# Rounding of a quantised weight moved to GpSimd, one spectra copy split in two, one small scaling moved, and all engine orders rewritten, in an eight-core transformer block kernel

### What is the reference?

```python
x = x + autocorrelation(layernorm(x), ctx, ctx)          # spectra, top 9 lags, softmax of them
x = x + layernorm(x) @ quantize8(L0_ffn_weight).T + bias # the quantised layer
x = x + attention(layernorm(x), ctx; 32 heads, 8 kv)     # layer 1, with biases
x = x + low_rank_experts(layernorm(x))
x = x + group_attention(layernorm(x), ctx)
x = x + permuted_head_ffn(layernorm(x))
x = x + attention(layernorm(x), ctx; rope, causal)       # layer 3
x = x + nf4_ffn(layernorm(x), w1, w2, w3)                # weights rounded to 16 codes per block of 64

def quantize8(w):
    scale = max(abs(w)) / 127
    return clip(round(w / scale), -127, 127) * scale
```

### Which lines change?

The three operations that round and clip the 8-bit weight go from VectorE's `weight_maximum` thread to a new GpSimd thread `quantized`; VectorE keeps the reciprocal and signals it, and TensorE waits for a seventh signal in place of the sixth. The copy of the context spectra on ScalarE becomes two copies of two banks each; TensorE signals after the second and the fourth spectrum and after each of the two spectra of `xn`, and VectorE's product of two banks becomes two of one bank. The scaling of the key bias moves on ScalarE from the head of the `correlation` thread into the `keys_values` thread. The orders of all five engines are new strings.

```diff
 VECTOR_ORDER = (
-    "c1 s2 c3 w2 c2 w1 s1 w1 c1 w1 s1 w1 s1 c2 s1 c1 w1 s4 c2 s1 c1 s8 c1 s1 c1 s4 c1 s2 ...
+    "c1 s2 c3 w2 c2 w1 s1 w1 s1 w1 s1 c1 s3 c2 s1 c1 s6 c2 s1 c1 s9 c1 s4 c1 s2 c1 s2 ...
 GPSIMD_ORDER = (
-    "n2 c1 s11 n1 s1 c2 s3 c2 s8 n1 s3 c1 s3 n1 s11 n1 s11 n1 s11 n1 s9 k2 s4 ...
+    "c1 n2 s11 n1 w2 s2 w2 c2 s5 c1 n1 s3 c1 s4 c1 s4 n1 s10 n1 s17 n1 s11 n1 s11 n1 s7 c1 k2 ...
 SCALAR_ORDER = (
-    "s3 c2 p2 s1 k2 c1 s2 c1 s1 k1 s1 k1 c1 k1 s7 k1 c1 s3 p1 ...
+    "s2 p2 s2 c1 s1 c2 s1 k2 s1 c1 s2 k1 s4 c1 s2 k1 p1 k1 s1 t1 ...
...
@@ gpsimd
+            def quantized():
+                yield
+                yield
+                pool.wait_ge(w8_max, 6)
+                pool.tensor_scalar(w8, w8, w8_inv[:], ROUND, ALU.mult, ALU.add).then_inc(w8_step, 1)
+                yield
+                pool.wait_ge(w8_step, 1)
+                pool.tensor_scalar(w8, w8, ROUND, 127.0, ALU.subtract, ALU.min).then_inc(w8_step, 1)
+                yield
+                pool.wait_ge(w8_step, 2)
+                pool.tensor_scalar(w8, w8, -127.0, None, ALU.max).then_inc(w8_max, 1)
@@ tensor, correlation
                 for n, name in enumerate(("va", "vb", "voa", "vob")):
                     i = mm(bank(n), mat(name), ctx[:])
-                i.then_inc(a_spec, 1)
+                    if n % 2:
+                        i.then_inc(a_spec, 1)
                 yield 2
                 pe.wait_ge(s_xn, 1)
-                mm(bank(4), mat("qa"), xn[:])
+                mm(bank(4), mat("qa"), xn[:]).then_inc(a_q, 1)
                 mm(bank(5), mat("qb"), xn[:]).then_inc(a_q, 1)
                 yield 4
-                pe.wait_ge(a_prod, 1)
+                pe.wait_ge(a_prod, 2)
...
@@ tensor, quantized
-                pe.wait_ge(w8_max, 6)
+                pe.wait_ge(w8_max, 7)
@@ scalar, correlation
-                yield 0.1
-                act.wait_ge(in_attn, 16 * 4)
-                act.activation(bk[:], bk[:], ACT.Copy, scale=scale).then_inc(bk_scaled, 1)
                 yield 0.2
                 act.wait_ge(a_spec, 1)
-                act.copy(spec, ps[:, 0:4]).then_inc(a_spec_kept, 1)
+                act.copy(spec[:, 0:2], ps[:, 0:2]).then_inc(a_spec_kept, 1)
+                yield 5
+                act.wait_ge(a_spec, 2)
+                act.copy(spec[:, 2:4], ps[:, 2:4]).then_inc(a_spec_kept, 1)
...
@@ scalar, keys_values
                 yield
+                yield
+                act.wait_ge(in_attn, 16 * 4)
+                act.activation(bk[:], bk[:], ACT.Copy, scale=scale).then_inc(bk_scaled, 1)
@@ vector, correlation
                 yield 3
-                dve.wait_ge(a_q, 1)
                 dve.wait_ge(a_spec_kept, 1)
-                dve.tensor_tensor(tw[:, 0:2], ps[:, 4:6], spec[:, 0:2], ALU.mult).then_inc(a_prod, 1)
+                for n in (0, 1):
+                    dve.wait_ge(a_q, n + 1)
+                    dve.tensor_tensor(tw[:, n], bank(4 + n), spec[:, n], ALU.mult).then_inc(a_prod, 1)
@@ vector, weight_maximum
                 dve.wait_ge(w8_max, 5)
-                dve.reciprocal(w8_inv[:], w8_scale[:])
-                dve.drain()
-                dve.tensor_scalar(w8, w8, w8_inv[:], ROUND, ALU.mult, ALU.add)
-                yield
-                dve.drain()
-                dve.tensor_scalar(w8, w8, ROUND, 127.0, ALU.subtract, ALU.min)
-                yield
-                dve.drain()
-                dve.tensor_scalar(w8, w8, -127.0, None, ALU.max).then_inc(w8_max, 1)
+                dve.reciprocal(w8_inv[:], w8_scale[:]).then_inc(w8_max, 1)
```

More of the change, by code:

```diff
@@ L188 @@
 SYNC_ORDER = (
-    "i12 k5 o2 i1 o1 k1 q3 k1 q1 k1 q1 l2 q1 l2 k1 l2 o1 i2 l1 k1 q1 i2 l1 k1 i1 l1 q1 l1 o1 l1 q1 l1 o2 l6 q1 l3 o1 l4 o1 k1 l4 k1 q1 o1 k4 q1 o1 q2 o1 q2 "
-    "o1 q1 o4 "
+    "i13 k2 i2 k1 q2 k1 o3 k1 q1 i2 k3 q1 l2 q1 i1 l4 q1 o1 l2 q1 k1 q1 l3 q1 o2 l2 k1 l1 q1 o1 l2 k1 l2 o1 k1 l8 o1 l3 k1 q1 k1 o1 k1 o1 q1 k2 q3 o1 q1 o1 "
+    "q1 o4 "
 )
 TENSOR_ORDER = (
-    "c3 k3 w2 c1 w1 c2 k2 c2 k1 c2 t1 c2 k1 c3 t1 k1 c6 t1 c1 k1 c1 t1 c6 t1 c2 t1 c2 t1 c4 t1 c5 t1 k1 c3 t1 c4 k1 t1 k1 t1 c3 t1 c1 k1 c3 t1 c1 k1 c2 t1 "
-    "c1 k1 c1 t1 c3 t2 k1 c4 t1 c1 t1 k1 c20 t1 c10 t1 c3 t1 c1 t4 c1 t1 c1 t1 c1 t1 c1 t2 c2 t2 c1 "
+    "c3 w2 k2 w1 c3 k1 c2 k1 t1 k1 c1 t1 c1 k1 c2 k1 c1 t1 c2 k1 c1 t1 c8 t1 c5 t1 c1 t1 c2 k1 c2 t1 c4 k1 t1 c2 t1 c8 t1 c1 t1 k1 c4 t1 k1 c2 t1 c2 k1 c2 "
+    "t1 c1 k1 c1 t1 c1 t2 k1 c4 k1 t1 c3 k1 t1 c9 t1 c9 t1 c12 t1 c4 t4 c1 t1 c1 t1 c1 t1 c1 t2 c1 t2 c2 "
 )
 SCALAR_ORDER = (
[5 rows of a table removed]
[5 rows of a table added]
 )
 VECTOR_ORDER = (
[4 rows of a table removed]
[3 rows of a table added]
 )
 GPSIMD_ORDER = (
-    "n2 c1 s11 n1 s1 c2 s3 c2 s8 n1 s3 c1 s3 n1 s11 n1 s11 n1 s11 n1 s9 k2 s4 n1 s5 c2 s2 k1 s2 k1 s4 n1 s1 c3 k1 s4 c1 n1 s7 k1 s4 c1 s2 n1 s3 c1 k1 s6 c1 "
-    "s5 c1 n1 s6 c1 s4 k1 s2 n1 c1 s6 c1 s2 n1 s5 c1 s7 k1 n1 c1 s11 n1 s1 c1 s12 n1 s12 "
+    "c1 n2 s11 n1 w2 s2 w2 c2 s5 c1 n1 s3 c1 s4 c1 s4 n1 s10 n1 s17 n1 s11 n1 s11 n1 s7 c1 k2 s2 c1 s2 k1 n1 s7 c2 s1 k1 s1 c1 s1 c1 n1 s2 k1 s9 c1 n1 k1 s4 "
+    "c1 s1 k1 s4 c1 s3 n1 s1 c1 s1 k1 s6 c1 n1 s1 c1 k1 s8 c1 s5 n1 c1 s10 c1 n1 s11 n1 s3 c1 s1 n1 s19 "
 )
@@ L302, in program @@
         s_x, s_added, s_mean, s_root, s_xn, s_turned, s_xnT = sems("x_summed bias_added means root xn_made xn_turned xnT_made")
-        a_spec, a_spec_kept, a_q, a_prod, a_corr, a_top, a_exp, a_even, a_wT, a_wT_kept, a_we, a_wprod, a_out, w8_max, w8_y = sems(
-            "spectra spectra_kept q_spectra spectra_product corr top_found lags_exp lags_weighted lags_turned lags_kept weight_spectra weight_product correlated w8_max w8_product")
+        a_spec, a_spec_kept, a_q, a_prod, a_corr, a_top, a_exp, a_even, a_wT, a_wT_kept, a_we, a_wprod, a_out, w8_max, w8_step, w8_y = sems(
+            "spectra spectra_kept q_spectra spectra_product corr top_found lags_exp lags_weighted lags_turned lags_kept weight_spectra weight_product correlated w8_max w8_step w8_product")
         bk_scaled, b_scores, b_max, b_exp, b_prob, b_pT, b_pT_kept, b_q, b_qT, b_kv, b_kT, b_v, b_o, b_oT, b_rot, k_rot, s_mask_made, b_recip = sems(
@@ L557, in rises @@
                     yield from add(levels - 1)
-            in_turn(GPSIMD_ORDER, c=in_order(norms(), chain(), rotations()), k=rotated_keys(), n=scaled(), s=rises())
+            in_turn(GPSIMD_ORDER, c=in_order(norms(), chain(), rotations()), k=rotated_keys(), w=quantized(), n=scaled(), s=rises())
         @block.tensor
@@ L608, in correlation @@
                 pe.wait_ge(a_wT_kept, 1)
+                pe.wait_ge(a_spec_kept, 2)
                 for n, name in enumerate(("qa", "qb", "woa", "wob")):
@@ L1025, in correlation @@
                 yield 9
+                dve.wait_ge(a_spec_kept, 2)
                 for n in range(4):
```

### What did one profiled run look like?

The page is one execution under the profiler, slowest core; times in us unless marked ns, Lnnn a source line. Parts: engine busy times, 40 slices in busy tenths (PEclk is TensorE's granted clock), DMA queues, the critical chain, the costliest instruction groups (busy, mean ns, idle before and its releaser), DMA issues. The chain is left out here.

```text
span 414.7 us, 5387 instructions; the slowest of 8 cores (409.9 to 414.7 us)
## 1 busy us (share of the span) xinstructions
PE 311.8 (75%) x1696; PEld 233.0 (56%) x1696; DVE 351.6 (85%) x473; ACT 298.0 (72%) x531; POOL 312.5 (75%) x248
## 2 busy tenths in 40 slices
PE   0769769799879897494637649499788696979966
PEld 0354559768637563362337518497555373459955
DVE  2396998879789888998899897999999989899883
ACT  0632488998999997957317874698889688977940
POOL 0954469969996999988454967889797989859960
PEclk9988979999889989889566987979999999879989
DMA  7957644688970957361110212712656404100000
GB/s 190 255 164 253 189 167 157 212 295 247 340 283 3 209 195 229 116 240 51 51 51 2 57 45 73 282 48 91 219 194 247 136 17 176 62 2 2 0 0 27
DMA packets 16796, 57.82 MB, mean 139 GB/s; under 512 B 4992, under 2 KB 6528, under 8 KB 12416
## 3 DMA queue, kind: packets, MB, share of 16 engines
q1 hardware_dynamic: 14320, 48.89, 35.8%
q10 hardware_dynamic: 2448, 8.59, 6.6%
HBM read 57.21 MB, written 0.26 MB: 139 GB/s over the span
## 5 line engine op out<-in xcount | busy, mean ns | idle before, releaser
L1217 DVE SCALAR_TENSOR_TENSOR ps<-sign,ps 128x1024 f32<-128x1024 bf16 (+1 forms) x170 | 201.9, 1188 | 17.5 <-ACT ps L941 5.0
L924 ACT ACTIVATE sign<-v,shift 128x1024 bf16<-128x1024 f32 (+1 forms) x170 | 183.6, 1124 | 6.1 <-DVE ps L1217 3.6
L547 POOL TENSOR_TENSOR pooled<-pooled,slope 128x1024 f32<-128x1024 f32 (+1 forms) x51 | 116.1, 2277 | 3.4
L533 POOL TENSOR_SCALAR slope<-v 128x1024 f32<-128x1024 f32 (+1 forms) x68 | 69.0, 1014 | 6.4 <-POOL pooled L547 1.9
L564 PE MATMUL ps<-xnT,q_ring 128*128 128x128 f32 x512 | 67.8, 297 | 1.4 <-ACT xnT L817 1.4
L564 PEld LDWEIGHTS ps<-xnT,q_ring 128*128 128x128 f32 x512 | 66.5, 214 | 2.2 <-ACT xnT L817 2.2
L564 PE MATMUL ps<-o_ring,oT 128*128 128x512 f32 x128 | 59.5, 609 | 1.0 <-ACT oT L868 0.8
L504 POOL TENSOR_TENSOR v<-v,inv 128x1024 f32<-128x1024 f32 (+1 forms) x17 | 31.3, 1839 | 35.5 <-DVE inv L1202 35.4
L542 POOL TENSOR_SCALAR slope<-slope 128x1024 f32<-128x1024 f32 (+1 forms) x51 | 51.4, 1009 | 2.9
L564 PEld LDWEIGHTS ps<-o_ring,oT 128*128 128x128 f32 x128 | 23.6, 195 | 26.1 <-issue 24.1
L564 PE MATMUL ps<-ctxT,kv_ring 128*128 128x128 f32 x128 | 19.3, 298 | 9.2 <-DVE krot L1082 5.3
(11 more groups left out here) (178 smaller groups left out, 499.5 us busy)
## 6 DMA issues: line engine op xcount, KB each, us to landing
o_ring<-in_o SPq DMA_DIRECT2D x16, 1024.0 KB, 6.6
q_ring<-in_q SPq DMA_DIRECT2D x16, 1024.0 KB, 6.9
kv_ring<-in_kv SPq DMA_DIRECT2D x16, 512.0 KB, 6.1
v<-in_gates ACTq DMA_DIRECT2D x11, 512.0 KB, 5.2
v<-in_downs ACTq DMA_DIRECT2D x4, 512.0 KB, 3.7
region<-in_w SPq DMA_DIRECT2D x1, 1024.0 KB, 11.9
region<-in_wb SPq DMA_DIRECT2D x1, 1024.0 KB, 6.6
v<-in_downs ACTq DMA_DIRECT2D x2, 352.0 KB, 4.5
```

The costliest lines, as they stand in the source:

```text
L533: pool.tensor_scalar(tile_slope(n, j % 2), v_n, factor * STEEP, -at * STEEP, ALU.mult, ALU.add).then_inc(s_pool_step, 1)
L547: pool.tensor_tensor(sum_n, sum_n, tile_slope(n, j % 2), ALU.add).then_inc(s_pooled if j == levels - 1 else s_pool_step, 1)
L924: act.activation(tile_sign(n, k), tile_v(n), ACT.Sign, bias=shift[:, SIGNED[k + 1]:SIGNED[k + 1] + 1], scale=shifts[SIGNED[k + 1]][0]).the ...
L1217: dve.scalar_tensor_tensor(tile_sum(n), tile_sign(n, k), half_rise(SIGNED[k + 1]), tile_sum(n), ALU.mult, ALU.add).then_inc(s_step, 1)
```

### How long did it take before?

| | before |
| --- | --- |
| median of 3 runs (lowest to highest) | 416.35 us (416.2 to 417.28) |
| the profiled execution: its time, and the span of its slowest core | 416.52 us, 414.7 us |
| TensorE matmul busy | 311.8 us, 75% |
| VectorE busy | 351.6 us, 85%, 473 instructions |
| ScalarE busy | 298.0 us, 72%, 531 instructions |
| GpSimd busy | 312.5 us, 75%, 248 instructions |
| VectorE, adding signs into the PSUM sum (line 1217) | 201.9 us, 170 times |
| granted TensorE clock, per core | 0.888 to 0.901 |

### What happened to the run time?

Run time went up by 2.5%.

| | before | after |
| --- | --- | --- |
| median (lowest to highest) | 416.81 us (416.2 to 418.31), 4 runs | 427.5 us (425.99 to 428.25), 4 runs |
| ratio to before, 95% interval | | 1.0246 (1.0206 to 1.0287) |
| profiled execution, span of its slowest core | 416.52 us, 414.7 us | 425.99 us, 424.0 us |
| VectorE busy | 351.6 us | 348.9 us |
| GpSimd busy | 312.5 us | 326.2 us |

The kernel became 2.5% slower, 10.7 us by the medians, where 3 us less had been forecast. VectorE is relieved of 2.7 us, where 3.6 had been forecast. GpSimd has 13.7 us more to do, and the forecast gave it 6.1.

What follows compares the result with a forecast made beforehand. Bound by the first layer's dependent chain before 48 us, then by VectorE, except where ScalarE is nearly full. 416.35 less 3.6 us gave 412.75; with 0.5 us given back, 413.2 us was predicted, range 408.5 to 417.8 us.

Steps and rivals of the forecast that it cites:

- The rounding was priced at 2.0 us an operation on GpSimd: Rounding the 8-bit weight: about twice GpSimd's 1.01 us for 1024 columns, 2.0 us each, 6.1 us in all.
- The work was to fit into the 8.12 us: Ahead of the second layer's root: the rounding fits GpSimd's 8.12 us idle gap; x gains only about 0.8 us.
- VectorE's 3.6 us: Three operations, 3.75 us, leave VectorE; splitting a product adds about 0.15; the 3.6 us lead in code sums lasts.
- The new orders were taken as neutral: Orders of the engines: no net effect assumed, called the largest uncertainty, in both directions.
- The copy of the context spectra in two halves: Half copy about 0.95 instead of 1.85 us; product perhaps 0.5 us earlier, inside x's gain and not added.
- The strongest way to a slower kernel: Attention groups: one operation behind a wait, some 0.8 us a group over eight, ending near 419 us; slower overall: 0.22.

### Why was the prediction wrong?

The main cause of the measured outcome, 427.5 us where 413.2 had been forecast and the kernel before took 416.81, is the price of two GpSimd operations. The rounding moved to GpSimd has three operations of 128x2048. The forecast took each as twice an existing GpSimd operation of 1024 columns, 2.0 us, 6.1 us in all. In the changed kernel they took 1.97, 7.11 and 5.37 us, 14.45 us in all. In its profile the variance of the quantised layer's input starts right behind them at 52.42 us on the slowest core, against 45.93 us before, and VectorE waits 9.33 us for it. With those two operations written as multiply with add and as minimum with maximum, the same arithmetic, they took 1.90 and 1.89 us, 8.69 us less, and the kernel fell from 427.5 to 418.95 us, that is from 1.0246 to 1.0074 of the kernel before. With the orders of before and only the rounding moved, the same exchange of forms took the kernel from 429.27 to 420.45 us. The two differences, 8.55 and 8.82 us by the medians (7.2 and 9.2 us by the ratios to the kernel before), are about the 8.69 us of the operations. Of the 14.3 us between forecast and measured time some 8.5 are thus the two forms, some 3 are the gain on VectorE, which did not come, and the other 2.6 us are only in part explained, below.

Point by point:

- **The rounding was priced at 2.0 us an operation on GpSimd.** This step failed. The row that it was scaled from was a multiply with add, and the other GpSimd operation of that family in the kernel was a minimum with maximum. The first rounding operation is of that kind and took 1.97 us as forecast; the others are a subtract with minimum and a maximum alone, for which the trace before had no row of such size. Run alone on the chip they took 7.09 and 5.37 us, so neither their neighbours in the kernel nor the orders made them slow.
- **The work was to fit into the 8.12 us that GpSimd idled ahead of the quantised layer's norm.** It followed from that step and fell with it: 14.45 us don't fit. With the fast forms and the new orders it did fit: the variance started 0.22 us behind its input, and the norm came 2.0 us earlier than before (TensorE began to turn the normed input at 43.7 against 45.7 us, medians of the cores), where 0.8 us had been forecast. With the old orders it didn't even fit with fast forms, since VectorE's order handed over the reciprocal at 39 us only; the norm then came 1.1 us later than before.
- **VectorE's 3.6 us were to come off the end, as a lead in the code sums that it keeps, since VectorE is 85% busy.** This step failed too. Under the new orders the kernel took 418.95 us with the rounding on GpSimd in fast forms and 418.72 us with it on VectorE, though VectorE had 348.8 us to do in one and 353.3 us in the other. The lead was there and shrank: with the rounding off VectorE the first of the 17 tiles of codes was done 2.7 us earlier, the eighth 1.8, the eleventh 0.9 and the last 0.7 us earlier (medians of the cores). Which waits take it wasn't isolated. Under the old orders the move in fast forms made the kernel slower, 420.45 us or 1.0094 (1.006 to 1.0128) of before. There the first layer's sum started 2.3 us earlier, since VectorE was free for it, but GpSimd's order then held the norm back, and VectorE idled 3.83 and 1.46 us around it. Its fixed order puts the norm ahead of code sums that it could have done: four of them ran right behind it from 48.97 us, and ScalarE had made no sign since 35.40 us, so the first at least was ready all that time. The time taken off VectorE turned into waiting.
- **The new orders were taken as neutral.** They were not quite: with them, and with the half copies, but the rounding left on VectorE, the kernel took 1.0069 (1.004 to 1.0099) of before. In that run the norm of the quantised layer came 1.9 us earlier, and the norm behind it 2.5 us later than before. My own order of VectorE in that run put eight code turns between the two where the change has six: VectorE added the layer's product to `x` at 53.05 us, though TensorE had it at 51.46 us. So up to 1.6 us of the delay may be mine. With the fast forms and the change's own six turns the second norm still came 0.2 us later than before, although the first came 2.0 us earlier, and the median core took 413.8 us over its executions against 412.7 us of the kernel before, the slowest core 417.0 against 414.6 us (medians of the spans). So the new orders turn none of the early norm into time, and about half of the 0.7% lies in the slowest core alone. They aren't the main cause: the move alone, with the orders of before, was slower (429.27 us) than the whole change.
- **The copy of the context spectra in two halves.** Its size was right: the first half took 0.99 us where 0.95 were forecast, and the two products that wait for it took 1.29 us together, where 1.37 were. The product started 1.2 us earlier on the slowest core, not 0.5; 0.86 us of this is the shorter copy, and part of the other is that the core got its input 0.4 us earlier.
- **The strongest way to a slower kernel was to be one operation of the attention groups behind a wait, near 419 us.** The direction was right and the mechanism wrong: the loss sits ahead of attention, all of it is there at 66 us, and the first attention took 119.9 us from its norm to the next where it had taken 123.4.

**The clock.** In the profiled executions the changed kernel had a mean granted clock of 0.786 to 0.802 over its cores, against 0.888 to 0.901 before, and TensorE was busy 27 us more. That is a companion and mostly not a cause. During the wait TensorE stood idle for 10.91 us on the slowest core, the clock went to 0.50 of full speed, the 1.2 GHz level, and the product with the rounded weight then took 6.56 us (the changed kernel, then the kernel with the fast forms, then the kernel before):

```profile
44.00:48.00 4.00, 0.00 (x0) 0.00 (x0) 0.06 (x1) 0.00 (x0) 3.92 (x2) 0.78 0.99 297
48.00:52.00 4.00, 0.00 (x0) 0.00 (x0) 0.00 (x0) 0.00 (x0) 4.00 (x1) 0.50 0.42 137
...
53.99 1.11 PE L584 MATMUL ps<-ident,xn 128*128 128x128 f32 x4 [10.91 <-DVE xn L999]
55.78 6.56 PE L575 MATMUL ps<-region,xnT 128*128 128x512 f32 x8 [0.67 <-ACT xnT L830]
...
47.66 5.11 PE L575 MATMUL ps<-region,xnT 128*128 128x512 f32 x8 [0.68 <-ACT xnT L830]
...
48.92 3.67 PE L564 MATMUL ps<-region,xnT 128*128 128x512 f32 x8 [0.76 <-ACT xnT L817]
```

The first two rows are the busy time by stretch (length, TensorE's matmuls, weight loads, VectorE, ScalarE, GpSimd, clock, DMA share, GB/s). In the kernel with fast forms TensorE's wait for the normed input was 2.62 us, and the clock stood at 0.50 from 48 to 50 us, in the middle of the product; in the kernel before the wait was 1.11 us, and the clock stayed at 1.00 from 48 to 52 us. So this part is worth some 1.5 us against the kernel with fast forms, beside the 8.69 us, and 2.9 us against the kernel before. From 80 to 160 us the clock in the changed kernel stood at 0.81, where the kernel before had 0.91 to 0.96. Yet the first attention and its neighbours, from one norm to the next, took 119.9 us there and 121.2 us in the kernel with fast forms, which had 0.98 and 0.96 in those stretches; from the second norm to the end it was 354.6 against 356.3 us. No cost of the lower clock shows there. In the kernel before it is about 1 us at most: one of its executions had four cores at 0.795 to 0.800 and the other four at 0.888 to 0.897, with spans of 412.7 to 414.3 us and 410.9 to 413.3 us, and took 416.19 us. The Trainium skill, in "TensorE: Matmul & The Clock Gate", Part 1, describes a peak-current limiter that takes a die to 13/16 of the clock once three of its cores run dense matmuls. The 0.81 of these rows agrees with that fraction; why every core of the changed kernel had a mean between 0.771 and 0.825 in all four executions, and the kernel before only some cores in some executions, was not tried.

### What carries over to other kernels?

Price an operation that moves to GpSimd by a row of exactly its pair of operators, not by its width: here the same 128x2048 took 1.9, 5.4 or 7.1 us by the pair alone, and rewriting two operations into cheap pairs gave back 8.5 us by the medians. Before taking an engine's busy share as its price, look at what its fixed order would do with the freed time; here VectorE was 85% busy, and 4.5 us less work for it were worth nothing on the slowest core and 0.7 us on the median one. A gap in an engine is usable only from the moment at which the moved work's own input arrives until the next item on the chain, and both ends have to be read from the timeline.

### What did the runs show of the hardware?

- GpSimd's tensor-with-scalar operation on 128x2048 float32 took 1.89 to 1.97 us for multiply with add and for minimum with maximum, 5.36 to 5.37 us for a single operator (add, minimum or maximum), and 7.08 to 7.10 us for subtract with minimum, add with minimum and multiply with subtract. That is 0.92 to 0.96, 2.6 and 3.5 ns a column. Alone and in the eight-core kernel the times agree to 0.02 us. On VectorE the same three rounding operations had taken 1.29, 1.23 and 1.23 us.
- The Trainium skill, "GPSIMD Engine Reference", section 4.1 "Engine selection", has operations with one input roughly at line rate on GpSimd. The 1.9 us rows agree; the 5.4 and 7.1 us rows, of one input as well, don't, and the measurement decides.
- The addition of the bias on GpSimd (128x512) took 2.31 us in the kernel before, where VectorE's third rounding operation ran from 47.55 to 48.78 us beside it, and 1.27 us in the changed kernel, where no such operation did. In the kernel with new orders and the rounding on VectorE, GpSimd's sum of 128x1024 took 3.34 us from 31.05 us on, where it took 2.35 us elsewhere, and VectorE's first rounding operation, from 30.40 us on beside it, took 1.78 us instead of 1.29. That the two engines slow each other in these pairs is what both rows suggest; it was not tried by itself.
